# First cross-attention: query and output weights used in fp32 instead of as bf16 high and low parts, and the order of waits

### What does this kernel compute?

```python
hidden = jnp.concatenate([context, latents], axis=1)        # 128 + 64 keys
q = (latents @ Wq.T)                                        # 512 -> 16*96
k, v = hidden @ Wk.T, hidden @ Wv.T                         # 512 -> 4*96
scores = jnp.einsum('bkgqd,bksd->bkgqs', q, k) * scale
attn = softmax(scores)
out = jnp.einsum('bkgqs,bksd->bkgqd', attn, v)
return out @ Wo.T                                           # 16*96 -> 512
```

### What does the change do?

The eight chunks `wq0_0` to `wq0_3` and `wo0_0` to `wo0_3` are no longer staged and split. Each is loaded as fp32 straight into its ring slot once the chunk that was there before has been used. The query and output products with them are one fp32 matmul instead of three bf16 ones. For the query products, VectorE makes an fp32 copy `xT32` of the transposed, normalised latents; for the output products ScalarE evacuates the attention output once, as fp32, and VectorE's low part of it falls away. The load of `wq0_0` comes second, after that of `wk0` and ahead of that of the context. In many jobs of all stages, waits are put in another order, or done only at the first of several jobs.

```diff
+WHOLE = "wq0_0 wq0_1 wq0_2 wq0_3 wo0_0 wo0_1 wo0_2 wo0_3"
 START = """
-wk0/0.act.pool warm0/12 stat/0 stat/1 ...
-ctx/1.act.dve ctx/3.act.pool kc/0 wq0_0/0.act.pool wq0_0/1.act.pool kl/0 ev wq0_0/2.act.dve wq0_0/3.act.pool ev wv0/0.act.pool q/0 q/2 ev q/1
+wq0_0 wk0/0.act.pool warm0/12 stat/0 stat/1 ...
+ctx/1.act.dve ctx/3.act.pool kc/0 kl/0 ev ev wv0/0.act.pool q/0 q/2 ev q/1
...
             def load(c):
+                if c.whole:
+                    if c.freed is not None:
+                        sp.wait_ge(*pe_done(c.freed))
+                    sp.dma_start(whole_buf(c), a[c.name]).then_inc(whole_in[c.name], 16)
+                    return
...
                 if k == "split" and j.hi_by == "act":
-                    act.wait_ge(*part_arrived(j))
-                    if j.c.freed is not None:
+                    if j.hi_first and j.c.freed is not None:
                         act.wait_ge(*pe_done(j.c.freed))
+                    if j.hi_first or j.c.name in PIECEWISE:
+                        act.wait_ge(*part_arrived(j))
...
                 elif k == "sx":
-                    act.wait_ge(sm["nmax"], j.U + 1)
                     if j.U >= 2:
                         act.wait_ge(sm["p_ok"], j.U - 1)
+                    act.wait_ge(sm["nmax"], j.U + 1)
...
                 elif k == "pe":
                     act.wait_ge(sm["pv_full"], j.U + 1)
+                    if whole_out(j):
+                        act.activation(att32(j.kv)[0:hd, ...], pv[0:hd, at:at + 4 * L]..., ACT.Copy).then_inc(sm["pv_free"], 1)
+                        continue
...
+                    if k == "xt" and j.s == 0:
+                        dve.tensor_copy(xT32[:, :, j.t * P:(j.t + 1) * P], bank(j)...).then_inc(sm["x32_ok"], 1)
...
                 elif k == "t":
-                    pe.wait_ge(sm["p_ok"], j.U + 1)
                     if j.U >= 1:
                         pe.wait_ge(sm["t_free"], j.U)
+                    pe.wait_ge(sm["p_ok"], j.U + 1)
...
                     for i in range(KC):
-                        mm = product(ps[:, 0:TOK], lambda s: w[:, s, i, m], lambda s: xT[:, s, i, :], i == 0, i == KC - 1)
+                        if chunks[j.chunks[0]].whole:
+                            mm = pe.matmul(ps[:, 0:TOK], w[:, i, m], xT32[:, i, :], start=i == 0, stop=i == KC - 1, skip_group_check=True)
+                        else:
+                            mm = product(...)
...
                     for t in j.tiles:
+                        if chunks[j.chunks[0]].whole:
+                            mm = pe.matmul(tile_out[t], att32(j.kv)[0:hd, j.h, t * P:(t + 1) * P], w[:, j.h % 4, :], ...)
+                            continue
                         mm = product(tile_out[t], ...)
```

More of the change, by code:

```diff
@@ L84, in __init__ @@
         self.n, self.parts = None, []
+        self.whole = name in WHOLE.split()
 class Split(Job):
@@ L331, in plan_start @@
         p.evacuate(len(p.pending) - 1)
+    elif name == "wq0_0":
+        p.begin(name)
     elif name == "kc":
@@ L477, in place_chunks @@
     for name in reversed(names):
-        need = latest[name] = min(need, clock[uses[name]] - MARGIN) - PIECES * PACE
+        need = latest[name] = min(need, clock[uses[name]] - MARGIN) - (0 if chunks[name].whole else PIECES * PACE)
     at = {}
-    n, then = 0, 0.0
+    n, then, staged = 0, 0.0, 0
     for n_in, name in enumerate(names):
         c = chunks[name]
-        c.n = n_in
+        if c.whole:
+            continue
+        c.n, staged = staged, staged + 1
         w = c.k * c.m // PIECES
@@ L510, in place_chunks @@
         jobs.append(j)
+    met = set()
     count = {"act": 0, "dve": 0, "pool": 0, "dve lo": 0}
@@ L516, in place_chunks @@
             j.hi_n = count[j.hi_by]
+            j.hi_first = (j.c, j.hi_by) not in met
+            met.add((j.c, j.hi_by))
             by = "pool" if j.lo_by == "pool" else "dve lo"
@@ L643, in build_program @@
         mixed = {X0: v0x, X1: v1x}
+        xT32 = Carve(GB * KV * X0.hd, k1T[:, :].rearrange("p s v b k -> p (s v b k)"))([KC, TOK], F32)
         queries, atts = {X0: q0, X1: q1}, {X0: att0, X1: att1}
@@ L675, in weights, with whole_buf @@
             c = chunks[name]
+            if c.whole:
+                return whole_buf(c).rearrange("p (k m) -> p k m", k=c.k)
             return chunk_buf(c)[0:c.rows, :, 0:c.k * c.m].rearrange("p s (k m) -> p s k m", k=c.k)
+        def whole_buf(c):
+            return ring[0:c.rows, c.slot].rearrange("p s k -> p (s k)").bitcast(F32)[:, 0:c.k * c.m]
         def fe(kind):
@@ L756, in by_row, with att32, whole_out @@
             return ap.rearrange("p (g t) -> p g t", t=L)
+        def att32(kv):
+            return att0[:, kv % 2].rearrange("p s h t -> p (s h t)").bitcast(F32).rearrange("p (h t) -> p h t", h=4)
+        def whole_out(j):
+            return j.c is X0 and chunks[f"wo0_{j.kv}"].whole
+        split_units = {}
+        for j in jobs:
+            if j.kind == "pe" and not whole_out(j):
+                split_units[j.U] = len(split_units) + 1
         def raw_place(kind):
@@ L796, in build_program @@
         x_in = [sem(f"x_in{t}") for t in range(NT)]
+        staged_loads = [c for c in loads if not c.whole]
+        whole_in = {c.name: sem(f"{c.name}_in") for c in loads if c.whole}
         piece_in = {name: [sem(f"{name}_in{i}") for i in range(n)] for name, n in PIECEWISE.items()}
@@ L860, in load @@
             def load(c):
+                if c.whole:
+                    if c.freed is not None:
+                        sp.wait_ge(*pe_done(c.freed))
+                    sp.dma_start(whole_buf(c), a[c.name]).then_inc(whole_in[c.name], 16)
+                    return
                 if c.n >= STAGES_IN:
-                    for done in split_done(loads[c.n - STAGES_IN]):
+                    for done in split_done(staged_loads[c.n - STAGES_IN]):
                         sp.wait_ge(*done)
@@ L947, in _ @@
                 elif k == "ph":
-                    act.wait_ge(sm["rinv_ok"], j.U + 1)
                     if j.U >= 2:
                         act.wait_ge(sm["t_full"], j.U - 1)
+                    act.wait_ge(sm["rinv_ok"], j.U + 1)
                     for i in range(2):
@@ L962, in _ @@
                     hd, at = j.c.hd, (j.U % 2) * 4 * L
+                    if whole_out(j):
+                        act.activation(att32(j.kv)[0:hd, 4 * j.half:4 * j.half + 4, j.b * L:(j.b + 1) * L],
+                                       pv[0:hd, at:at + 4 * L].rearrange("p (h t) -> p h t", h=4), ACT.Copy).then_inc(sm["pv_free"], 1)
+                        continue
                     act.activation(atts[j.c][0:hd, j.kv % 2, HI, 4 * j.half:4 * j.half + 4, j.b * L:(j.b + 1) * L],
@@ L1016, in _ @@
                 elif k == "at":
+                    if j.t and j.h == 0:
+                        act.wait_ge(sm["proj_full"], attended[j.a, 1])
                     act.wait_ge(sm["at_full"], j.A + 1)
-                    if j.t:
-                        act.wait_ge(sm["proj_full"], attended[j.a, 1])
                     act.activation(turned_probs(j, HI), turned_bank(j), ACT.Copy).then_inc(sm["at_hi"], 1)
                 elif k == "u":
-                    act.wait_ge(sm["proj_full"], j.F + 1)
                     if j.t:
                         act.wait_ge(sm["h_lo"], j.half + 1)
+                    act.wait_ge(sm["proj_full"], j.F + 1)
                     act.activation(h32[:, j.half], proj[j.F % 2], ACT.Relu).then_inc(sm["proj_hi"], 1)
@@ L1064, in _ @@
                     if j.hi_by == "dve":
-                        dve.wait_ge(*part_arrived(j))
-                        if j.c.freed is not None:
+                        if j.hi_first and j.c.freed is not None:
                             dve.wait_ge(*pe_done(j.c.freed))
+                        if j.hi_first or j.c.name in PIECEWISE:
+                            dve.wait_ge(*part_arrived(j))
                         dve.tensor_copy(split(j.c, HI, j.cols), staged(j.c, j.cols)).then_inc(sm["hi_dve"], 1)
@@ L1119, in _ @@
                     ins.then_inc(sm["p_ok"], 1)
-                elif k == "pe":
-                    dve.wait_ge(sm["pv_hi"], j.U + 1)
+                elif k == "pe" and j.U in split_units:
+                    dve.wait_ge(sm["pv_hi"], split_units[j.U])
                     hd, at = j.c.hd, (j.U % 2) * 4 * L
@@ L1282, in product, with operands @@
                 return mm
+            def operands(j):
+                k = j.kind
+                if k == "q" and chunks[j.chunks[0]].whole:
+                    return 0
+                if k in ("kl", "q"):
+                    return ready[j.c.stage, "x", 1]
+                if k == "vl":
+                    return ready[j.c.stage, "x", j.t]
+                if k in ("sq", "sk", "sv"):
+                    return ready[1 if j.a == 0 else 4, "x", j.t]
+                if k == "ap":
+                    return ready[1 if j.a == 0 else 4, "v", j.b // 2]
+                if k == "ao":
```

(40 more changed lines are left out.)

24 lines of the change are left out of this document (9 added, 15 removed).

### What did one profiled run look like?

The page is one execution under the profiler, slowest core; times in us unless marked ns, Lnnn a source line. Parts: engine busy times, 40 slices in busy tenths (PEclk is TensorE's granted clock), DMA queues, the critical chain, the costliest instruction groups (busy, mean ns, idle before and its releaser), DMA issues.

```text
span 509.5 us, 11580 instructions; the slowest of 8 cores (501.3 to 509.5 us)
## 1 busy us (share of the span) xinstructions
PE 402.2 (79%) x3661; PEld 267.2 (52%) x3661; DVE 320.6 (63%) x713; ACT 289.6 (57%) x902; POOL 194.3 (38%) x189
## 2 busy tenths in 40 slices
PE   3868597987868845788868998799999998775675
PEld 1344456655467423376427676577676554554431
DVE  4564559468744685456556576668688647568554
ACT  2538968557235765222242488776677764469712
POOL 3343644064652232336334443246457334300021
PEclk8689979879978775799989999989999999897597
DMA  7632942223430121322022422224223401000001
GB/s 210 179 122 40 243 157 84 84 84 93 173 129 2 43 84 28 114 94 100 0 84 91 158 84 84 84 84 151 98 91 120 167 15 71 1 3 2 1 3 41
DMA packets 7995, 44.51 MB, mean 87 GB/s; under 512 B 1024, under 2 KB 1152, under 8 KB 3840
## 3 DMA queue, kind: packets, MB, share of 16 engines
q1 hardware_dynamic: 7936, 43.77, 26.4%
HBM read 43.24 MB, written 0.52 MB: 86 GB/s over the span
## 4 chain that ended last, share of the span: by engine, by line
PE 43%; ACT 19%; DVE 18%; issue 15%; POOL 2%; DMA 1%; DVEq 1%; ACTq 0%; SPq 0%; POOLq 0%
PE banks L1281 35%; ACT area L1013 5%; ACT halves L953 3%; PE banks L1370 2%; DVE halves L1117 2%; ACT area L937 2%; DVE ring L1068 2%; DVE area L1102 2%; DMA stage<-w_wk 1%; ACT ring L933 1%; PE banks L1381 1%; PE banks L1459 1%; ACT area L944 1%; POOL small L906 1%; DVE small L1081 1%
## 5 line engine op out<-in xcount | busy, mean ns | idle before, releaser
L902 POOL TENSOR_TENSOR ring<-stage,ring 128x512 bf16<-128x512 f32 (+4 forms) x149 | 164.5, 1115 | 227.2 <-DVE ring L1068 195.9
L1281 PE MATMUL banks<-xT,ring 128*128 128x256 bf16 (+1 forms) x1116 | 105.7, 254 | 13.1 <-DVE xT L1102 3.5
L1281 PEld LDWEIGHTS banks<-xT,ring 128*128 128x128 bf16 x1116 | 90.3, 102 | 27.6 <-issue 18.7
L1281 PE MATMUL banks<-ring,area 128*128 128x512 bf16 (+1 forms) x348 | 91.5, 414 | 4.4 <-DVE area L1102 3.4
L937 ACT ACTIVATE area<-banks 128x256 bf16<-128x256 f32 (+5 forms) x100 | 42.4, 426 | 40.1 <-PE banks L1281 31.9
L1068 DVE CAST ring<-stage 128x512 bf16<-128x512 f32 (+4 forms) x121 | 63.5, 540 | 0.1
L1117 DVE SCALAR_TENSOR_TENSOR halves<-area,small,halves 128x192 bf16<-128x192 f32 x96 | 44.0, 498 | 24.7 <-ACT halves L953 24.3
L1281 PEld LDWEIGHTS banks<-ring,area 128*128 128x128 bf16 (+1 forms) x348 | 35.6, 105 | 45.4 <-issue 17.6
L1102 DVE TENSOR_TENSOR area<-banks,area 128x256 bf16<-128x256 f32 (+3 forms) x76 | 32.9, 435 | 21.8 <-ACT k1T L937 12.6
L953 ACT ACTIVATE halves<-area,small 128x192 bf16<-128x192 f32 x96 | 38.2, 447 | 13.0 <-DVE small L1113 13.0
L959 ACT ACTIVATE area<-banks 128x768 bf16<-128x768 bf16 x48 | 38.9, 809 | 9.8 <-PE banks L1370 8.9
(11 more groups left out here) (164 smaller groups left out, 619.2 us busy)
## 6 DMA issues: line engine op xcount, KB each, us to landing
stage<-w_wq SPq DMA_DIRECT2D x8, 1024.0 KB, 4.9
stage<-w_wo SPq DMA_DIRECT2D x8, 1024.0 KB, 4.9
stage<-w_wq SPq DMA_DIRECT2D x4, 768.0 KB, 4.9
stage<-w_wo SPq DMA_DIRECT2D x4, 768.0 KB, 7.4
stage<-w_a_wq SPq DMA_DIRECT2D x2, 1024.0 KB, 5.8
stage<-w_a_wo SPq DMA_DIRECT2D x2, 1024.0 KB, 4.7
stage<-w_up SPq DMA_DIRECT2D x2, 1024.0 KB, 5.0
stage<-w_down SPq DMA_DIRECT2D x2, 1024.0 KB, 5.4
```

The lines of the kernel that those rows point to most:

```text
L902: pool.tensor_tensor(split(j.c, LO, j.cols), staged(j.c, j.cols), split(j.c, HI, j.cols), ALU.subtract).then_inc(sm["lo_pool"], 1)
L1281: mm = pe.matmul(ps, stat(s), mov(m), start=first and n == 0, stop=last and n == 2, skip_group_check=True)
```

### How long did it take before?

| | before |
|---|---|
| time, median of 3 runs | 510.76 us |
| the profiled execution | 511.04 us |
| its span on the slowest core (spans of all cores) | 509.5 us (501.3 to 509.5) |
| TensorE matmul busy | 402.2 us (79%) |
| VectorE busy | 320.6 us (63%) |
| ScalarE busy | 289.6 us (57%) |
| GpSimd busy | 194.3 us (38%) |
| low parts of weights on GpSimd, line 902 | 164.5 us, 149 instructions |
| high parts of weights on VectorE, line 1068 | 63.5 us, 121 instructions |
| shares of the chain that ended last | TensorE 43%, ScalarE 19%, VectorE 18%, issue 15% |

### Did it help?

Run time went down by 1.4%.

The changed kernel took 503.15 us (median of 4 runs, 502.75 to 506.54), beside 510.85 us for the kernel before in the same comparison: a ratio of 0.9862, 95% interval 0.9818 to 0.9906. The execution profiled is the slowest of the four, 506.54 us. Wherever a mean over several executions of a kernel is given, one in which the cores of a die ran longer at a lower clock is left out.

What follows compares the result with a forecast made beforehand. The prediction held that no engine alone bounds the kernel where the change acts. Its terms, 6 - 4 - 4 - 2 + 1.5 + 1, gave -1.5 us; allowing more for VectorE's relief and the clock, it forecast 508.5 us, range 502 to 516.

Steps and rivals of the forecast that it cites:

- Dearer matmuls: 12 query and 16 output heads: 0.43 us more each, 12 us of TensorE, about half hidden: plus 6 us.
- Relief of ScalarE and VectorE with the steadier clock: Casts leave both engines: minus 4 us from 45 to 60 us, minus 4 us in later pauses with low clock.
- Start: Context lands nearly 4 us later; query products no longer waiting for splits win back most: plus 1.5 us.
- Reordered waits: All latency-bound stages: shorter steps between engines, minus 2 us.
- The end of the stage: Output products that close the stage are on its path in part: plus 1 us.

### Why was the prediction right, and where it was mis-sized?

The forecast was 508.5 us with a range of 502 to 516 and faster as the likelier side; the time was 503.15 us. Direction and range held, but the gain was 7.6 us and the forecast gain about 2, and misses of several us on both sides partly cancelled. In what follows, the clock deficit of a stage is the time lost to the lower clock: one minus the granted clock, times the time.

**The main cause.** The change took casts and subtractions of weights off ScalarE, VectorE and GpSimd in the first cross-attention. TensorE had waited there for ScalarE and VectorE in rows of pauses (2.2, 1.7 and 0.8 us within 7 us on one core), and after such a row its granted clock fell from 2.4 to 1.2 GHz (1.00 to 0.50 in the rows). With 28 of the 32 pairs of cast and subtraction put back as idle work, whose data no matmul needs, the changed kernel took 509.5 us instead of 503.15: the stage from the first score product to the first residual add grew from 92.8 to 99.9 us (mean of the cores), of which about 3.5 us are clock deficit and the rest longer pauses. The Trainium skill, "TensorE: Matmul & The Clock Gate", section "Part 1: The HAM clock gate", says that "the default state is throttled, and activity releases the throttle", with two levels. The traces agree for the two levels (0.50 inside a fall, 1.00 outside) and for the fall after pauses.

**Dearer matmuls, forecast plus 6.** The forecast took 0.43 us more for each of 28 heads, 12 us in all, half of it hidden. The timeline gives 1.72 to 1.76 us a head in fp32 against 1.30 to 1.31 in bf16. With bf16 matmuls of 1.36 us a head in place of the fp32 ones, which is about 10.5 us less work, the mean span fell by 5.5 us. So the size was right and about half was hidden. The price itself was right by luck: the forecast read 1.92 us as two fp32 matmuls of 512 columns, but these were the two records of one matmul, at a granted clock of 0.50. Both slips are a factor of two, and they cancel.

**Relief of ScalarE and VectorE with the steadier clock, forecast minus 8.** The forecast gave 4 us for the stretch from 45 to 60 us in which ScalarE was full, and 4 us for later pauses with their low clock. The mechanism was right, and by the mean of the cores so was its size: 7.1 us of the stage by the idle casts. The forecast named VectorE alone for the pauses; the longest of them, 2.2 us, was for ScalarE. GpSimd may have a share: VectorE's two instructions for the low part of the probabilities took 1.5 to 1.7 us beside a row of subtractions on GpSimd and 0.75 us without; the three engines were not told apart.

**The slowest core, no term in the forecast.** The forecast read one core, but the kernel is timed by its slowest. In the kernel before, the clock deficit in the stage was 5.1 us on some cores and 10.2 us on the two slowest, and in seven executions the slowest core ended 4.5 to 6.3 us over the mean; in the changed kernel it ended 1.2 to 2.0 us over it in three of four executions and 4.2 in the other. That is about 3 us of the measured gain. It did not come from the relief: with the casts back as idle work all cores had the same deficit of the stage, about 5 us, and the slowest core ended 0.9 to 3.1 us over the mean. Which part of the change evens out the cores stays open.

**Start, forecast plus 1.5.** This is the term that was mis-sized most: the first score product came 5.1 us later (3.8 to 5.1 us in the profiled executions of four kernels with this start). The forecast blamed the context, which now lands behind another 768 KB: nearly 4 us later, it said. Its first cast came 2.3 us later (15.9 us against 13.6 on one core). Loading the context first left the time at 503.19 us and the first score at 37.0 us instead of 37.7, so that is a small part at most. What the forecast had left out is that VectorE now makes two fp32 copies of 0.68 us ahead of the context's low parts. With the copies moved behind them, the first score came at 35.5 us, 0.9 to 2.2 us earlier, and the kernel took 501.4 us. A longer stay at the lower clock (deficit before the first score 7.9 us against 5.4) and dearer query products make up the rest; they were not priced apart.

**Reordered waits, forecast minus 2.** With the waits alone changed the kernel took 504.6 us, 6.2 us less; with the fp32 weights alone 505.0 us, 5.8 less; with both 503.15. So the waits are worth more than forecast by themselves, and little on top of the weights: the mean span is 499.7 us with and without them. The waits alone shortened the second cross-attention by 3.3 us and left the first at 99.0 us. In the full change the second cross-attention is as long as before, 188.5 us, with 1.7 us more clock deficit than before, which used up what the shorter steps gave. The instructions of that stage stand in the same order in both kernels; why the clock falls once more in one of them stays open.

**The end of the stage, forecast plus 1.** This was not priced by itself; it is inside the 5.5 us for the fp32 matmuls.

Two things are not settled. The kernel with idle casts needs 99.9 us for the first cross-attention and the kernel before 99.0, although its matmuls are 5 us dearer in effect. So some 4 us came from other parts of the change, 1.9 us of them clock deficit (7.0 us before, about 5 with the idle casts): 16 subtractions on VectorE that fell away, products that no longer wait for split weights. They were not told apart. The order of waits is not among them, since it left this stage as long as before. And the stages after the first cross-attention gained 3.3 us together in the two traces, while their clock deficit fell by 1.9 us in the first self-attention and 1.9 us in the rest, and rose by 1.7 us in the second cross-attention; no run isolated them.

### What carries over to other kernels?

Where the engines that feed TensorE are full, taking work off them can pay even if it makes the matmuls dearer: a third more TensorE time in 28 products cost about 5.5 us, and the casts and subtractions that this saved were worth 7. Price a pause of TensorE with the clock that follows it, and on every core, since the slowest one is timed and the falls differ from core to core. A new operand copy belongs in the engine's next wait, not ahead of what TensorE is waiting for.

### What was not expected of the hardware?

In the second cross-attention all eight cores of a kernel had the same clock deficit: 1.7 us in the kernel with the waits alone, 3.4 us before and 5.1 us in the changed kernel, for the same instructions in the same order. So the same stage can lose more or less to the clock by its timing alone, and a gain there need not add to one made elsewhere.

Equal VectorE instructions took unequal times beside a busy GpSimd. In the first cross-attention of the kernel before, the one for the low part of the probabilities took from 0.40 to 1.41 us; in the changed kernel, as long as GpSimd did nothing, none of them took more than 0.42 us. No run changed GpSimd's work alone.

An fp32 matmul also loads its weights more slowly: 202 ns for one load of 128x128 in the query products against 103 ns in bf16. At 256 and 512 columns it does not show: heads of both kinds take nearly the same time from start to start, 1.76 and 1.72 us, with twice as many loads in the former.
